# Handing every fourth drive product of two scan loops from VectorE to GpSimd

## The chip, the cores and the metric

One Trainium2 chip, and of it one core. The time is that of the device in microseconds (us). Engines are called PE (TensorE), DVE (VectorE), ACT (ScalarE), POOL (GpSimd) and SP (SyncE). Some 0.2% of the time, about 6 us, is what a measurement of this kernel can tell from no change.

## The reference

Four small layers act on four sequences of 750 steps and 64 features, of which a first convolution leaves 623. Two of them hold selective scans, and the change is in these alone. The first layer's (loop 0 below), cut to what matters, with 128 channels and 16 states:

```python
dt = softplus(u @ dt_proj + dt_proj_bias); Bm = u @ B_proj; Cm = u @ C_proj
def step(h, inp):
    dA = jnp.exp(dt_t[:, None, :] * A[None])
    dBu = (dt_t * B_t)[:, None, :] * u_t[:, :, None]     # the drive product
    h = dA * h + dBu                                      # the scan
    y = jnp.einsum('bds,bs->bd', h, C_t)                  # the read and its sum
```

The last layer (loop 3) does the same twice, forwards and on the reversed sequence ("f" and "b"):

```python
dA = jnp.exp(delta[..., None] * A)
dBx = (delta * x)[..., None] * Bp[:, :, None, :]
h = a * h + bb
y = jnp.einsum('bdn,bn->bd', h, c)
```

## The kernel before, in words

Engines run programs of their own, in an order written by hand, and wait for each other by counted semaphores. Four loops over the four sequences ("batches") follow one another; loops 0 and 3 hold the scans. A scan stage has 16 products k = 0 to 15, each a tile of 128 partitions by 744 columns (the sequence). Loop 0 has one stage of 16 in each batch, 64 in all; loop 3 has two (f, then b), 128 in all.

For product k the engines do this:

- PE broadcasts row k of the input to all partitions into a PSUM slot ("rep k"). In loop 0 that takes six matmuls (L613, three bf16 parts of the value) into one of three slots; in loop 3 two matmuls (L2289) into one of two slots. PE also broadcasts the read factors in loop 3 (L2289 too) and sums the reads ("sum k", L625 and L2298). Its order in a step is rep k, then in loop 3 the read factors of k - 1, then sum k - 3.
- ACT makes the decay k (L657, L2361) and in loop 3 copies the read factors k - 1 from PSUM (L2369). Decay k waits for scan k - 2.
- DVE multiplies rep k in place in PSUM by a tile in SBUF ("product k", L696 and L2446), and then runs scan k (L701, L2451) from the decay in SBUF and the product in PSUM. Scan k waits for read k - 2, since there are two buffers for a scan's result.
- POOL makes read k (L770, L2391), scan k times the read factors, three tiles in SBUF. In loop 0 it also has, after read k, a piece of another job in products 8 to 15 of batches 0 and 3 and in 0 to 7 of batch 2.

Before rep 3 in loop 0 and before rep 2 in loop 3 PE has a run of dummy matmuls (`pe_fill`). `Channel.put` and `get` hand out the PSUM slots in turn, with the count to wait for.

Of the kernel before, what the change touches and what calls it, by code (L numbers as in the profile page):

```python
# [30 lines left out]
ALU = mybir.AluOpType  # L31
# [21 lines left out]
DS = 16  # L53
# [34 lines left out]

PER_BATCH = dict(
    a0_decay=16, a0_read=16, a0_scanned=16, a0_summed=16, a2_probs=6, a2_probs_used=6, a3_bc=2, a3_conv=2,  # L90
    a3_delta=2, a3_dl=2, a3_split=2, a3_u=2, a3_xs=2, a3_y=2, a3b_decay=16, a3b_read=16, a3b_reads_free=16,
    a3b_scanned=16, a3b_summed=16, a3f_decay=16, a3f_read=16, a3f_reads_free=16, a3f_scanned=16, a3f_summed=16,
    f0_high=5, f0_mplaced=48, f0_parts=5, f0_probs_used=36, f0_stacked=2, f1_high=2, f1_mplaced=48,
    f1_parts=2, f1_probs_used=9, f1_rotated=2, f1_stacked=2, f1e_act=22, f1e_act_used=22, f1e_hidden=22,
# [47 lines left out]
def audio_tower(nc, x, pack, selectors, w2s, ups, out):  # L142
    ctx = ExitStack()
    with ctx:
# [54 lines left out]
        def past(name):  # L199
            return batch[0] * PER_BATCH.get(name, 1)  # L200
# [379 lines left out]

        A0 = dict(xT=F[0], u=F[1], sz=F[2], dt=F[3], Bm=F[4], Cm=F[5], t=F[6], a=F[7], y=F[8])

        def scan0_pe(pe):
            A = chan("a0_proj", singles(0, 3))
            for_next(conv_turn_pe, pe)
            pe_fill(pe, 2.2)
            pe_turn(pe, A, xn, D, "a0_normed")
            pe.wait_ge(S("a0_xT"), past("a0_xT") + 1)
            pe_project(pe, A, P("a0_xp", 0, 128), A0["xT"][0:D, :], 128)
            pe_project(pe, A, P("a0_xp", 128, 256), A0["xT"][0:D, :], 128)  # L590
            pe.wait_ge(S("a0_u"), past("a0_u") + 1)
            for n in ("a0_dt", "a0_B", "a0_C"):
                pe_project(pe, A, P(n), A0["u"], 128)
            for_next(conv_taps_pe, pe)
            pe.wait_ge(S("a0_split"), past("a0_split") + 1)
            if batch[0] == 0:
                pe.wait_ge(selectors_ready, 1)
            pe.wait_ge(A.free, A.n_put)
            R = chan("a0_rep", runs(0, 6))
            Y = chan("a0_sum", pairs(6, 8))  # L600
            n = 16 * NB
            for k in range(n + 3):
                if k < n:
                    b, g = divmod(k, 16)
                    q, r = slice(32 * (g // 4), 32 * (g // 4) + 32), g % 4
                    ps, w = R.put()
                    if k == 3:
                        pe_fill(pe, 9.3)
                    if w > 0:
                        pe.wait_ge(S("a0_scanned"), w)  # L610
                    for part in HALVES:
                        for i in range(3):
                            ins = pe.matmul(ps[:, part], selrep[q, r * 128:(r + 1) * 128],  # L613
                                            Hb[i][q, part], start=(i == 0), stop=(i == 2))
                    ins.then_inc(R.full, 1)
                if k >= 3:
                    i = k - 3
                    q, r = i % 16 // 4, i % 4
                    if i % 16 == 0:
                        y, w = Y.put()  # L620
                        if w > 0:
                            pe.wait_ge(Y.free, w)
                    pe.wait_ge(S("a0_read"), past("a0_read") + i + 1)
                    for c in range(2):
                        ins = pe.matmul(y[32 * q:32 * q + 32, c, 0:CH], P("sel_sum", 32 * r, 32 * r + 32),  # L625
                                        RC[i % 2][:, cols(c)], start=(r == 0), stop=(r == 3))
                    ins.then_inc(S("a0_summed"), 1)
                    if i % 16 == 15:
                        pe.drain().then_inc(Y.full, 1)
            pe_fill(pe, 1.6, 5)  # L630
            pe.wait_ge(S("a0_y"), past("a0_y") + 1)
            Y2 = chan("a0_out", singles(0, 4))
            pe_tokens(pe, Y2, [(A0["y"], P("a0_out"))], D)

        def scan0_act(act):
            act_table(act, ACT.Sqrt)
            for_next(conv_act, act)
            act.wait_ge(S("a0_var"), past("a0_var") + 1)
            act.activation(st_std[:, 0:T], st_var[:, 0:T], ACT.Sqrt).then_inc(S("a0_std"), 1)
            act_table(act, ACT.Silu)  # L640
            A = chan("a0_proj", None)
            act_empty(act, A, A0["xT"], D, signal="a0_xT")
            act_empty(act, A, A0["u"], 128, func=ACT.Silu, signal="a0_u")
            act_empty(act, A, A0["sz"], 128, func=ACT.Silu)
            act_table(act, ACT.Exp)
            act_empty(act, A, A0["t"], 128, bias=P("a0_dtb"))
            act_empty(act, A, A0["Bm"], 128)
            act_empty(act, A, A0["Cm"], 128, signal="a0_BC")
            softplus_act(act, A0["t"], A0["a"], "a0_sp")
            softplus_ln_act(act, A0["a"], A0["dt"], "a0_sp")  # L650
            act_table(act, ACT.Exp)
            act.wait_ge(S("a0_dt"), past("a0_dt") + 1)
            for k in range(16 * NB):
                b, g = divmod(k, 16)
                if k >= 2:
                    act.wait_ge(S("a0_scanned"), past("a0_scanned") + k - 1)
                act.activation(RA[k % 2], A0["dt"][:, b * LB:(b + 1) * LB], ACT.Exp,  # L657
                               scale=nA0[:, g:g + 1]).then_inc(S("a0_decay"), 1)
                n = 16 * batch[0] + k
                if n // UPS_PIECES != 5:  # L660
                    split_ups_act(act, n)
                if k >= 11 and (n - 3) // UPS_PIECES == 5:
                    split_ups_act(act, n - 3)
            if batch[0] == 2:
                for n in range(45, 48):
                    split_ups_act(act, n)
# [13 lines left out]
        def scan0_dve(dve):  # L680
# [11 lines left out]
            R = chan("a0_rep", None)  # L692
            for k in range(16):
                ps, w = R.get()
                dve.wait_ge(R.full, w)
                dve.tensor_tensor(ps, ps, A0["Bm"][:, :], ALU.mult)  # L696
                dve.wait_ge(S("a0_decay"), past("a0_decay") + k + 1)
                if k >= 2:
                    dve.wait_ge(S("a0_read"), past("a0_read") + k - 1)
                dve.drain()  # L700
                dve.tensor_tensor_scan(RS[k % 2][:, :], RA[k % 2][:, :], ps, 0.0, ALU.mult,  # L701
                                       ALU.add).then_inc(S("a0_scanned"), 1)
# [61 lines left out]
        def scan0_pool(pool):  # L764

            for k in range(16):
                pool.wait_ge(S("a0_scanned"), past("a0_scanned") + k + 1)
                if k >= 2:
                    pool.wait_ge(S("a0_summed"), past("a0_summed") + k - 1)
                pool.tensor_tensor(RC[k % 2][:, :], RS[k % 2][:, :], A0["Cm"][:, :], ALU.mult).then_inc(S("a0_read"), 1)  # L770
                split_ups_pool(pool, 16 * batch[0] + k)
# [1475 lines left out]
        def scan3_pe(pe):  # L2247
# [19 lines left out]
            for di, dn in enumerate("fb"):  # L2267
# [8 lines left out]
                for k in range(n + 3):  # L2276
                    for i, o, C in ((k, 0, RD), (k - 1, 16, RR)):

                        if 0 <= i < n:
                            ps, w = C.put()  # L2280
                            if C is RD and i == 2:
                                if di == 1:
                                    pe.wait_ge(S("a3_y"), past("a3_y") + 1)
                                pe_fill(pe, (9.4, 2.0)[di])
                            if w > 0:
                                pe.wait_ge(S(f"a3{dn}_scanned") if C is RD else C.free, w)
                            for c in range(2):
                                to, part = (ps[:, HALVES[c]], HALVES[c]) if C is RD else (ps[:, c, 0:CH], cols(c))
                                ins = pe.matmul(to, selbn[:, (i + o) * 128:(i + o + 1) * 128],  # L2289
# [24 lines left out]
        def scan3_act(act):  # L2314
# [38 lines left out]
            for di, dn in enumerate("fb"):  # L2353
# [3 lines left out]
                for k in range(DS + 1):  # L2357
                    if k < DS:
                        if k >= 2:
                            act.wait_ge(S(f"a3{dn}_scanned"), past(f"a3{dn}_scanned") + k - 1)  # L2360
                        act.activation(RA[k % 2][:, 0:L], Z["delta"][:, 0:L], ACT.Exp,  # L2361
                                       scale=nA3[:, di, k:k + 1]).then_inc(S(f"a3{dn}_decay"), 1)
                    if k >= 1:
                        i = k - 1
                        ps, w = RR.get()
# [17 lines left out]
        def scan3_pool(pool):  # L2383

            for dn in "fb":
                for k in range(DS):
                    pool.wait_ge(S(f"a3{dn}_scanned"), past(f"a3{dn}_scanned") + k + 1)
                    pool.wait_ge(chan(f"a3{dn}_reads", None).free, past(f"a3{dn}_reads_free") + k + 1)
                    if k >= 2:
# [3 lines left out]
        def scan3_dve(dve):  # L2393
# [35 lines left out]
            for di, dn in enumerate("fb"):  # L2429
# [11 lines left out]
                RD = chan(f"a3{dn}_drive", None)  # L2441
                fl = (lambda z: z[:, 0:L]) if di == 0 else (lambda z: z[:, L - 1::-1])
                for k in range(DS):
                    ps, w = RD.get()
                    dve.wait_ge(RD.full, w)
                    dve.tensor_tensor(ps, ps, Z["dx"], ALU.mult)  # L2446
                    dve.wait_ge(S(f"a3{dn}_decay"), past(f"a3{dn}_decay") + k + 1)
                    if k >= 2:
                        dve.wait_ge(S(f"a3{dn}_read"), past(f"a3{dn}_read") + k - 1)
# [501 lines left out]
```

## Time and profile before

| | |
|---|---|
| median of 3 runs | 3129.42 us (3124.34 to 3130.0) |
| the profiled execution's own time | 3117.19 us |
| its span, first to last instruction | 3115.3 us |
| busy: PE, DVE, ACT, POOL | 2671.2, 1854.7, 1317.5, 606.7 us |
| mean granted TensorE clock | 0.901 of full speed |

The profiled execution is 12.2 us (0.4%) under the median of the timed runs. Busy time of an engine is a mean over stages that have different limits, so for the change only the stretches of the scans count, and in them the engine that is never idle.

### The profile page before, as it was taken

Reading aid. Unit: us, or ns where it says so; the run is one execution under the profiler, and the core shown is the slowest. Engines: PE = TensorE matmul, PEld = TensorE weight load, DVE = VectorE, ACT = ScalarE, POOL = GpSimd, SP = SyncE. Lnnn points to the kernel's source line nnn. Section 1 sums busy time; section 2 is a strip of 40 time slices with the busy share of each in tenths; the row PEclk is TensorE's granted clock in tenths of the full one; section 3 lists DMA queues with packets and bytes.
Section 4 is the critical chain, followed back from the end, with each engine's and each line's share of the span. In section 5 each row is a group of like instructions: output and inputs, shape, how many; then the busy total and the mean of one; then the engine's idle time right before and its main releaser. Section 6 shows DMA issues by size and latency. Waiting matters only on the chain.

```text
span 3115.3 us, 48311 instructions
## 1 busy us (share of the span) xinstructions
PE 2671.2 (86%) x18789; PEld 1670.8 (54%) x18789; DVE 1854.7 (60%) x3260; ACT 1317.5 (42%) x2545; POOL 606.7 (19%) x463
## 2 busy tenths in 40 slices
PE   8988888878878879889889889888899787887978
PEld 5555354554554556667545445445345475654746
DVE  6777672762762753355555445346336959678595
ACT  4444315325325334232454354354405545464453
POOL 2434300000000000000031222222253504234051
PEclk9999759688688689889999899989999999999999
DMA  4000000000000000010000000000000000000000
GB/s 150 6 1 1 1 2 1 1 2 1 1 2 1 1 2 1 1 40 16 1 1 1 1 1 1 1 1 1 1 0 1 1 4 1 1 4 1 4 1 4
DMA packets 11070, 20.38 MB, mean 7 GB/s; under 512 B 9449, under 2 KB 9689, under 8 KB 9945
## 3 DMA queue, kind: packets, MB, share of 16 engines
q1 hardware_dynamic: 10840, 17.29, 1.6%
q8 instruction: 148, 2.42, 0.3%
q14 instruction: 82, 0.67, 0.1%
HBM read 16.17 MB, written 0.76 MB: 5 GB/s over the span
## 4 chain that ended last, share of the span: by engine, by line
PE 47%; DVE 21%; DVEq 9%; issue 7%; ACT 5%; ACTq 2%; PEldq 2%; POOLq 2%; POOL 2%; PEld 1%; DMA 1%; SPq 1%
PE psum L416 6%; DVEq L2450 5%; PE psum L1780 5%; DVE SCB L2451 4%; PE psum L1781 4%; PE psum L436 4%; PE psum L999 3%; DVE mx L1046 3%; PE psum L982 3%; PE psum L455 3%; PE psum L934 2%; PE psum L1714 2%; PE psum L843 1%; PE psum L427 1%; ACT FB L443 1%
## 5 line engine op out<-in xcount | busy, mean ns | idle before, releaser
L416 PE MATMUL psum<-identb 128*128 128x128 bf16 x6065 | 400.2, 233 | 22.5 <-DVEq L2406 14.4
L416 PEld LDWEIGHTS psum<-identb 128*128 128x128 bf16 x6065 | 384.4, 105 | 47.9 <-issue 25.8
L2391 POOL TENSOR_TENSOR SCB<-SCB,FB 128x744 f32<-128x744 f32 x128 | 226.5, 1770 | 472.5 <-DVE SCB L2451 448.6
L1046 DVE TENSOR_REDUCE mx<-psum 124x2 f32<-124x248 f32 (+2 forms) x360 | 253.7, 755 | 54.4 <-PE psum L941 25.1
L1841 POOL TENSOR_TENSOR weights<-sx_all 124x512 f32<-124x512 f32 x24 | 30.8, 1285 | 1270.8 <-DVE sx_all L1802 1236.6
L1033 ACT ACTIVATE SCB<-psum 124x744 f32<-124x744 f32 x360 | 216.3, 650 | 102.4 <-PE psum L985 73.9
L1844 POOL TENSOR_TENSOR weights<-weights,sx_all 124x512 f32<-124x512 f32 x144 | 162.3, 1127 | 494.3 <-DVE sx_all L1802 287.7
L934 PE MATMUL psum<-FB 96*124 96x124 bf16 (+2 forms) x720 | 196.1, 352 | 46.4 <-DVE mx L1046 36.6
L2451 DVE TENSOR_TENSOR_SCAN SCB<-SCB,psum 128x743 f32<-128x743 f32 x128 | 217.8, 1701 | 10.4 <-issue 1.3
L1781 PE MATMUL psum<-tree_w,weights 127*124 127x512 f32 x384 | 208.9, 626 | 0.0
L2298 PE MATMUL psum<-SCB,weights 128*128 128x372 f32 x512 | 182.6, 478 | 16.4 <-POOL SCB L2391 16.4
L1794 ACT ACTIVATE sx_all<-psum,weights 124x64 f32<-124x64 f32 x744 | 162.6, 328 | 62.6 <-PE psum L1781 58.2
L982 PE MATMUL psum<-FB 99*124 99x372 bf16 x720 | 162.7, 310 | 30.5 <-DMA FB<-MR 17.1
L1802 DVE TENSOR_TENSOR sx_all<-psum,weights 124x512 f32<-124x512 f32 x99 | 68.0, 690 | 170.5 <-PE psum L1781 169.1
L436 PE MATMUL psum<-FB,weights 64*128 64x372 f32 (+4 forms) x368 | 153.5, 555 | 17.0 <-ACTq L445 11.2
L402 ACT ACT_TABLE_LOAD x85 | 109.1, 1283 | 136.8 <-SPq L2700 103.0
L982 PEld LDWEIGHTS psum<-FB 99*124 99x124 bf16 x720 | 90.5, 138 | 136.9 <-ACT SCB L1033 107.7
L1071 DVE COPY tree_w<-psum 128x372 f32<-128x372 f32 x32 | 17.5, 546 | 242.5 <-PEq L1004 242.5
L934 PEld LDWEIGHTS psum<-FB 96*124 96x124 bf16 x720 | 105.9, 163 | 99.3 <-DVE mx L1046 68.7
L2289 PE MATMUL psum<-Hb,selbn 96*128 96x372 bf16 (+2 forms) x512 | 104.8, 328 | 58.1 <-DVE SCB L2451 55.9
L443 ACT ACTIVATE FB<-psum 128x372 f32<-128x372 f32 (+4 forms) x164 | 73.9, 474 | 174.3 <-PE psum L427 83.7
L770 POOL TENSOR_TENSOR SCB<-SCB,FB 128x744 f32<-128x744 f32 x64 | 112.8, 1764 | 165.0 <-DVE SCB L701 159.3
(446 smaller groups left out, 5289.2 us busy)
## 6 DMA issues: line engine op xcount, KB each, us to landing
weights<-pack_dram SPq DMA_DIRECT2D x3, 1497.0 KB, 10.7
tree_w<-selectors_dram SPq DMA_DIRECT2D x1, 2048.0 KB, 9.1
tree_w<-w2s_dram SPq DMA_DIRECT2D x1, 2048.0 KB
tree_w<-w2s_dram SPq DMA_DIRECT2D x1, 2032.0 KB
tree_w<-ups_dram SPq DMA_DIRECT2D x1, 1920.0 KB, 8.8
vtok<-x_dram SPq DMA_DIRECT2D x8, 186.0 KB
tree_w<-selectors_dram SPq DMA_DIRECT2D x1, 960.0 KB, 4.6
weights<-pack_dram SPq DMA_DIRECT2D x1, 790.0 KB, 4.3
```

The costliest lines, as they stand in the source:

```text
L416: pe.matmul(PS[:, bank, 384:512], identb[:, :], identb[:, :], start=True, stop=True)
L436: pe.matmul(ps[0:rows, 0:CH], weights, src[:, cols(c)], start=True, stop=True).then_inc(A.full, 1)
L934: ins = pe.matmul(ps[0:P0, m, 0:wd], Q6[0:96, e * NH + n, tcols(i)], K6[0:96, n, kc * CH:kc * CH + wd], start=True, stop=True)
L982: ins = pe.matmul(ps[0:P0, m, 0:wd], K6[0:99, n, tcols(j)], Q6[0:99, e * NH + n, c * CH + off:(c + 1) * CH], start=True, stop=True)
L1033: act.activation(PT[ku % 4][:, :, 0:wd], ps[0:P0, :, 0:wd], ACT.Exp).then_inc(SB.free, 1)
L1046: dve.tensor_reduce(mx[:, e, 2 * p:2 * p + 2, kc, i], ps[0:P0, :, 0:wd], AX.X, ALU.max).then_inc(SA.free, 1)
L1781: pe.matmul(ps[0:P0, :], lower[0:127, tcols(t)], W2N[0:127, 1, 512 * m:512 * m + 512], start=False, stop=True).then_inc(S("f2_full"), 1)
L1794: ins = act.activation(RING[g % 3][:, d, :], TREE_BANKS[g % 2][0:P0, d * D:(d + 1) * D], ACT.Identity, scale=TREE_X[b % 2][:, t, 8 * m + d ...
L1844: pool.tensor_tensor(part_sum, part_sum, flat, ALU.add).then_inc(S("f2_added"), 1)
L2298: ins = pe.matmul(y[:, c, 0:CH], P("ident"), RC[i % 2][:, cols(c)], start=(i == 0), stop=(i == n - 1))
L2391: pool.tensor_tensor(RC[k % 2], RS[k % 2], CS[k % 2], ALU.mult).then_inc(S(f"a3{dn}_read"), 1)
L2451: dve.tensor_tensor_scan(fl(RS[k % 2]), fl(RA[k % 2]), fl(ps), 0.0, ALU.mult, ALU.add).then_inc(S(f"a3{dn}_scanned"), 1)
```

## The change

In loop 3 products 3, 7, 11 and 15 of each stage, and in loop 0 of batches 0 to 3 products (3, 7), (3, 7, 11, 15), (11, 15) and (3, 7), are made by POOL: 32 and 10. POOL reads no PSUM here, so ACT first copies the broadcast into one tile in SBUF, `DRIVE`, one step ahead. POOL multiplies `DRIVE` in place ahead of read k - 2. DVE skips its product and runs scan k with `DRIVE` as the input that was in PSUM. In loop 3 PE's broadcasts come in another order, k = 0, 1, 3, 2, 4, 5, 7, 6 and so on, and the broadcast in the exchanged place waits for ACT's copy of the one ahead.

```diff
+        DRIVE = RB[0]
+        BY_POOL0 = [(3, 7), (3, 7, 11, 15), (11, 15), (3, 7)]
+        BY_POOL3 = (3, 7, 11, 15)
...
+            for k in range(DS):
+                if k + 1 in BY_POOL3:
+                    order += [k + 1, k]
+                elif k not in BY_POOL3:
+                    order.append(k)
...
@@ scan0_act
                                scale=nA0[:, g:g + 1]).then_inc(S("a0_decay"), 1)
+                if k + 1 in BY_POOL0[batch[0]]:
+                    R = chan("a0_rep", None)
+                    act.wait_ge(R.full, 16 * batch[0] + k + 2)
+                    act.activation(DRIVE, R.slots[(k + 1) % 3], ACT.Identity).then_inc(S("a0_copied"), 1)
@@ scan0_dve
-                dve.wait_ge(R.full, w)
-                dve.tensor_tensor(ps, ps, A0["Bm"][:, :], ALU.mult)
+                if k in BY_POOL0[batch[0]]:
+                    ps = DRIVE
+                    dve.wait_ge(S("a0_driven"), nth_drive0(k))
+                else:
+                    dve.wait_ge(R.full, w)
+                    dve.tensor_tensor(ps, ps, A0["Bm"][:, :], ALU.mult)
@@ scan0_pool
             for k in range(16):
+                if k + 2 in BY_POOL0[batch[0]]:
+                    pool.wait_ge(S("a0_copied"), nth_drive0(k + 2))
+                    pool.tensor_tensor(DRIVE, DRIVE, A0["Bm"][:, :], ALU.mult).then_inc(S("a0_driven"), 1)
                 pool.wait_ge(S("a0_scanned"), past("a0_scanned") + k + 1)
@@ scan3_pe
+                            if C is RD:
+                                i, slot, held = PLAN3[k]
+                                ps = RD.slots[slot]
...
+                                if held in BY_POOL3:
+                                    pe.wait_ge(S(f"a3{dn}_copied"), nth_drive3(held))
+                                elif held is not None:
+                                    pe.wait_ge(S(f"a3{dn}_scanned"), past(f"a3{dn}_scanned") + held + 1)
@@ scan3_act
+                    if k + 1 in BY_POOL3:
+                        RD = chan(f"a3{dn}_drive", None)
+                        at = [z[0] for z in PLAN3].index(k + 1)
+                        act.wait_ge(RD.full, DS * batch[0] + at + 1)
+                        act.activation(DRIVE, RD.slots[PLAN3[at][1]], ACT.Identity).then_inc(S(f"a3{dn}_copied"), 1)
@@ scan3_pool
+                    if k + 2 in BY_POOL3:
+                        pool.wait_ge(S(f"a3{dn}_copied"), nth_drive3(k + 2))
+                        pool.tensor_tensor(DRIVE, DRIVE, WAYS["fb".index(dn)]["dx"], ALU.mult).then_inc(S(f"a3{dn}_driven"), 1)
@@ scan3_dve
+                    if k in BY_POOL3:
+                        ps = DRIVE
+                        dve.wait_ge(S(f"a3{dn}_driven"), nth_drive3(k))
```

On POOL at the start of a stage of loop 3 (f, batch 0), the reads (L2391) stood in a row before; their waits are for ACT's copy of the read factors, for the scan and for PE's sum:

```order
305 L2391 TENSOR_TENSOR SCB<-SCB,FB 128x744 [waits iteration_over,signal10,signal13]
306 L2391 TENSOR_TENSOR SCB<-SCB,FB 128x744 [waits signal10,signal13]
307 L2391 TENSOR_TENSOR SCB<-SCB,FB 128x744 [waits signal15,signal10,signal13] x14
```

Now the drive products (L2443) stand between the reads (L2448), and wait for ACT's copy (signal14):

```order
323 L2448 TENSOR_TENSOR SCB<-SCB,FB 128x744 [waits iteration_over,signal10,signal13]
324 L2443 TENSOR_TENSOR SCB<-SCB,FB 128x744 [waits signal14]
325 L2448 TENSOR_TENSOR SCB<-SCB,FB 128x744 [waits signal10,signal13]
326 L2448 TENSOR_TENSOR SCB<-SCB,FB 128x744 [waits signal16,signal10,signal13] x3
327 L2443 TENSOR_TENSOR SCB<-SCB,FB 128x744 [waits signal14]
328 L2448 TENSOR_TENSOR SCB<-SCB,FB 128x744 [waits signal16,signal10,signal13] x4
```

Product 3 stands ahead of read 1, product 7 ahead of read 5: the read that scan k waits for is behind product k.

On DVE at the same place, before, each scan (L2451, listed as SCALAR_TENSOR_TENSOR) has a product (L2446) ahead of it:

```order
1719 L2446 TENSOR_TENSOR psum<-psum,FB 128x744 [waits signal7]
1720 L2451 SCALAR_TENSOR_TENSOR SCB<-SCB,psum 128x743 [waits signal14,signal57]
1721 L2446 TENSOR_TENSOR psum<-psum,FB 128x744 [waits signal7]
1722 L2451 SCALAR_TENSOR_TENSOR SCB<-SCB,psum 128x743 [waits signal14,signal57]
1723 L2446 TENSOR_TENSOR psum<-psum,FB 128x744 [waits signal7]
```

Now (L2508 the product, L2513 the scan) scan 3 follows scan 2 at once, and waits for a read (signal15), its decay (signal59) and the drive product (signal70):

```order
1709 L2508 TENSOR_TENSOR psum<-psum,FB 128x744 [waits signal7]
1710 L2513 SCALAR_TENSOR_TENSOR SCB<-SCB,psum 128x743 [waits signal15,signal59]
1711 L2513 SCALAR_TENSOR_TENSOR SCB<-SCB 128x743 [waits signal15,signal59,signal70]
1712 L2508 TENSOR_TENSOR psum<-psum,FB 128x744 [waits signal7]
1713 L2513 SCALAR_TENSOR_TENSOR SCB<-SCB,psum 128x743 [waits signal15,signal59]
```

One product is gone, and scan 3 has both its inputs in the SBUF tile SCB, where each other scan has one in SBUF and one in PSUM.

## Rows read from the trace of the kernel before

**Rows 1.** Groups by line and shape: busy us, mean ns of one, idle before.
```profile
L2391 POOL TENSOR_TENSOR SCB<-SCB,FB 128x744 f32<-128x744 f32 x128 | 226.5, 1770 | 472.5 <-DVE SCB L2451 448.6 <-ACT FB L2369 23.7
L2451 DVE TENSOR_TENSOR_SCAN SCB<-SCB,psum 128x743 f32<-128x743 f32 x128 | 217.8, 1701 | 10.4 <-issue 1.3
...
L701 DVE TENSOR_TENSOR_SCAN SCB<-SCB,psum 128x744 f32<-128x744 f32 x64 | 109.0, 1703 | 5.8 <-POOL SCB L770 1.3
...
L2369 ACT ACTIVATE FB<-psum 128x744 f32<-128x744 f32 x128 | 101.1, 790 | 32.1 <-PE psum L2289 32.1
...
L2446 DVE TENSOR_TENSOR psum<-psum,FB 128x744 f32<-128x744 f32 x64 | 58.8, 919 | 16.1 <-PE psum L2289 15.6
```

**Rows 2.** Timeline, loop 3, one step: start us, us, engine, instruction.
```profile
2402.12 1.70 DVE L2451 TENSOR_TENSOR_SCAN SCB<-SCB,psum 128x743 f32<-128x743 f32 x1
2403.74 0.92 DVE L2446 TENSOR_TENSOR psum<-psum,FB 128x744 f32<-128x744 f32 x1
2403.86 0.91 ACT L2361 ACTIVATE SCB<-FB,nA 128x743 f32<-128x743 f32 x1 [0.24 <-DVE SCB L2451]
...
2403.88 0.81 PE L2289 MATMUL psum<-Hb,selbn 96*128 96x512 bf16 x4 [0.55 <-DVE SCB L2451]
2403.90 1.77 POOL L2391 TENSOR_TENSOR SCB<-SCB,FB 128x744 f32<-128x744 f32 x1 [0.85 <-DVE SCB L2451]
...
2404.73 1.70 DVE L2451 TENSOR_TENSOR_SCAN SCB<-SCB,psum 128x743 f32<-128x743 f32 x1
```

**Rows 3.** Timeline, loop 3, start of stage f in batch 0, after PE's dummies.
```profile
2395.37 1.11 PE L2289 MATMUL psum<-Hb,selbn 96*128 96x512 bf16 x6
2395.89 0.94 DVE L2446 TENSOR_TENSOR psum<-psum,FB 128x744 f32<-128x744 f32 x1 [4.29 <-PE psum L2289]
...
2397.14 3.60 POOL L2391 TENSOR_TENSOR SCB<-SCB,FB 128x744 f32<-128x744 f32 x2 [6.29 <-ACT FB L2369]
...
2399.51 1.70 DVE L2451 TENSOR_TENSOR_SCAN SCB<-SCB,psum 128x743 f32<-128x743 f32 x1
```

**Rows 4.** Timeline, loop 0, batch 2: a scan that waits for a read.
```profile
237.33 1.77 POOL L770 TENSOR_TENSOR SCB<-SCB,FB 128x744 f32<-128x744 f32 x1
...
239.27 1.70 DVE L701 TENSOR_TENSOR_SCAN SCB<-SCB,psum 128x744 f32<-128x744 f32 x1 [0.33 <-POOL SCB L770]
```

**Rows 5.** Two lines' instructions: duration ns min/median/max, first and last start.
```profile
L1653 DVE SCALAR_TENSOR_TENSOR FB<-Hb,weights,FB x12: 989/990/991, 1404.1 to 3081.4; 96x744 f32<-96x744 bf16 x12
L1653 DVE SCALAR_TENSOR_TENSOR tree_w<-tree_w,weights x4: 2312/2314/2315, 2433.0 to 2997.4; 96x744 f32<-96x744 bf16 x4
...
L1844 POOL TENSOR_TENSOR weights<-weights,sx_all x144: 1088/1092/1842, 1541.4 to 2352.1; 124x512 f32<-124x512 f32 x144
```

**Rows 6.** Timeline, two places where DVE and POOL overlap.
```profile
1938.74 0.93 DVE L2129 TENSOR_TENSOR FB<-FB 128x744 f32<-128x744 f32 x1
...
1938.88 1.74 POOL L1844 TENSOR_TENSOR weights<-weights,sx_all 124x512 f32<-124x512 f32 x1 [7.21 <-ACTq L1796]
...
2432.59 1.96 POOL L2391 TENSOR_TENSOR SCB<-SCB,FB 128x744 f32<-128x744 f32 x1 [0.85 <-DVE SCB L2451]
...
2433.03 2.31 DVE L1653 SCALAR_TENSOR_TENSOR tree_w<-tree_w,weights 96x744 f32<-96x744 bf16 x1
```

**Rows 7.** Timeline, loop 0: starts of batches 0 and 1, and batch 1 later.
```profile
52.75 1.70 DVE L701 TENSOR_TENSOR_SCAN SCB<-SCB,psum 128x744 f32<-128x744 f32 x1
...
58.16 1.11 PE L613 MATMUL psum<-Hb,selrep 32*128 32x512 bf16 x6
...
137.88 1.77 POOL L770 TENSOR_TENSOR SCB<-SCB,FB 128x744 f32<-128x744 f32 x1 [40.09 <-DVE SCB L701]
...
139.92 1.11 PE L613 MATMUL psum<-Hb,selrep 32*128 32x512 bf16 x6
...
156.96 1.70 DVE L701 TENSOR_TENSOR_SCAN SCB<-SCB,psum 128x744 f32<-128x744 f32 x1
...
159.33 1.11 PE L613 MATMUL psum<-Hb,selrep 32*128 32x512 bf16 x6
```

More of the change, by code:

```diff
@@ L90 @@
     a0_decay=16, a0_read=16, a0_scanned=16, a0_summed=16, a2_probs=6, a2_probs_used=6, a3_bc=2, a3_conv=2,
-    a3_delta=2, a3_dl=2, a3_split=2, a3_u=2, a3_xs=2, a3_y=2, a3b_decay=16, a3b_read=16, a3b_reads_free=16,
+    a3_delta=2, a3_dl=2, a3_split=2, a3_u=2, a3_xs=2, a3_y=2, a3f_copied=4, a3b_copied=4, a3f_driven=4, a3b_driven=4, a3b_decay=16, a3b_read=16, a3b_reads_free=16,
     a3b_scanned=16, a3b_summed=16, a3f_decay=16, a3f_read=16, a3f_reads_free=16, a3f_scanned=16, a3f_summed=16,
@@ L581, in audio_tower, with nth_drive0, nth_drive3, drive_plan @@
         A0 = dict(xT=F[0], u=F[1], sz=F[2], dt=F[3], Bm=F[4], Cm=F[5], t=F[6], a=F[7], y=F[8])
+        DRIVE = RB[0]
+        BY_POOL0 = [(3, 7), (3, 7, 11, 15), (11, 15), (3, 7)]
+        BY_POOL3 = (3, 7, 11, 15)
+        def nth_drive0(k):
+            return sum(len(z) for z in BY_POOL0[:batch[0]]) + BY_POOL0[batch[0]].index(k) + 1
+        def nth_drive3(k):
+            return len(BY_POOL3) * batch[0] + BY_POOL3.index(k) + 1
+        def drive_plan():
+            order, held, plan = [], {0: None, 1: None}, []
+            for k in range(DS):
[3 more added lines that the diff above has]
+                    order.append(k)
+            for k in order:
+                if k + 1 in BY_POOL3:
+                    slot = [i for i in held if held[i] == k + 1][0]
+                else:
+                    slot = min(held, key=lambda i: (-1 if held[i] is None else held[i], i))
+                plan.append((k, slot, held[slot]))
+                held[slot] = k
+            return plan
+        PLAN3 = drive_plan()
         def scan0_pe(pe):
@@ L694, in scan0_dve @@
                 ps, w = R.get()
-                dve.wait_ge(R.full, w)
-                dve.tensor_tensor(ps, ps, A0["Bm"][:, :], ALU.mult)
+                if k in BY_POOL0[batch[0]]:
+                    ps = DRIVE
+                    dve.wait_ge(S("a0_driven"), nth_drive0(k))
+                else:
+                    dve.wait_ge(R.full, w)
+                    dve.tensor_tensor(ps, ps, A0["Bm"][:, :], ALU.mult)
                 dve.wait_ge(S("a0_decay"), past("a0_decay") + k + 1)
@@ L2279, in scan3_pe @@
                         if 0 <= i < n:
[L2280 to L2286, printed above, removed]
+                            if C is RD:
+                                i, slot, held = PLAN3[k]
+                                ps = RD.slots[slot]
+                                if k == 2:
+                                    if di == 1:
+                                        pe.wait_ge(S("a3_y"), past("a3_y") + 1)
+                                    pe_fill(pe, (9.4, 2.0)[di])
+                                if held in BY_POOL3:
+                                    pe.wait_ge(S(f"a3{dn}_copied"), nth_drive3(held))
+                                elif held is not None:
+                                    pe.wait_ge(S(f"a3{dn}_scanned"), past(f"a3{dn}_scanned") + held + 1)
+                            else:
+                                ps, w = C.put()
+                                if w > 0:
+                                    pe.wait_ge(C.free, w)
                             for c in range(2):
@@ L2362, in scan3_act @@
                                        scale=nA3[:, di, k:k + 1]).then_inc(S(f"a3{dn}_decay"), 1)
+                    if k + 1 in BY_POOL3:
+                        RD = chan(f"a3{dn}_drive", None)
+                        at = [z[0] for z in PLAN3].index(k + 1)
+                        act.wait_ge(RD.full, DS * batch[0] + at + 1)
+                        act.activation(DRIVE, RD.slots[PLAN3[at][1]], ACT.Identity).then_inc(S(f"a3{dn}_copied"), 1)
                     if k >= 1:
@@ L2443, in scan3_dve @@
                 for k in range(DS):
-                    ps, w = RD.get()
-                    dve.wait_ge(RD.full, w)
-                    dve.tensor_tensor(ps, ps, Z["dx"], ALU.mult)
+                    if k in BY_POOL3:
+                        ps = DRIVE
+                        dve.wait_ge(S(f"a3{dn}_driven"), nth_drive3(k))
+                    else:
+                        at = [z[0] for z in PLAN3].index(k)
+                        ps = RD.slots[PLAN3[at][1]]
+                        dve.wait_ge(RD.full, DS * batch[0] + at + 1)
+                        dve.tensor_tensor(ps, ps, Z["dx"], ALU.mult)
                     dve.wait_ge(S(f"a3{dn}_decay"), past(f"a3{dn}_decay") + k + 1)
```

## The prediction

> **What bounds the kernel now.** The change touches only the scan stages, so I read first the groups by line, then the timeline of one step, then the places where an engine waits. The groups give the size of things [rows 1]: 192 scans of 1.70 us and as many products of 0.92 us on DVE, and reads of 1.77 us on POOL. The reader is to see how little DVE is idle ahead of them (10.4 us before 128 scans, 16.1 us before 64 products, the latter by PE's dummies). One step of loop 3 [rows 2] shows why: scan 2402.12 to 2403.82, product at 2403.74, next scan at 2404.73. That is a period of 2.61 us with DVE alone on the path. ACT starts its decay 0.04 us after a scan and POOL its read 0.08 us after it, and both are through long before they are wanted: ACT works 0.91 + 0.79 us of 2.61, POOL 1.77. So a product taken off DVE can be worth something: without it, scan would follow scan by 1.70 + 0.07 = 1.77 us, and 2.61 - 1.77 = 0.84 us are saved. For 42 products that is 35 us. Whether it comes depends on what scan k then waits for.
>
> **POOL, ACT and PE in a stage of loop 3.** Take product 7 and count from the end of scan 4. ACT has the decay until 0.95 and adds the copy, 0.79 us by its other copies from PSUM [rows 1], until 1.74. That costs ACT nothing: 0.91 us of its step were free. POOL is in read 4 from 0.08 to 1.85, so it finds the copy ready. Its drive product has the shape of a read, three tiles of 128x744 in SBUF, and gets its price, 1.77 us. Back to back, two reads took 3.60 us, a gap of 0.06 [rows 3]. So drive 7 runs from 1.91 to 3.68, read 5 behind it to 5.51, read 6 to 7.34. PE's exchanged broadcast 6 begins after the copy, 1.74, and is usable 0.52 us later by [rows 3] (2395.37 to 2395.89), at about 2.3; DVE wants it at 2.53. I take nothing for that, and up to 0.3 us per product, 10 us in all, as the upper bound if PE's sum in front is not over.
>
> **DVE in the same step.** Scan 6 ends at 5.22 (two periods), and scan 7 could start at 5.29. But it needs read 5, which is now behind the drive product and ends at 5.51. A scan that waited for a read in loop 0 started 0.17 us after the read's end (239.10 to 239.27) [rows 4]. So scan 7 is let go at 5.68: 0.39 us of the 0.84 are lost to POOL's longer queue before anything else.
>
> **The two inputs in SBUF.** This is the price that decides, and the trace of before has no scan with both inputs in SBUF; its scans, one input in PSUM, take 1.701 to 1.703 us beside POOL's reads. The nearest rows are other DVE operations. The same scalar_tensor_tensor with two tensors in SBUF takes 0.99 us where POOL is idle and 2.31 us in the four places where it falls into a read [rows 5]. In one of them POOL runs 2432.59 to 2434.55 and DVE's instruction, started at 2433.03, ends at 2435.34, 0.79 us after POOL [rows 6]. So its 0.99 us of work begin only 0.20 us before POOL ends: it is held, not slowed. The other order exists too: a tensor_tensor on two SBUF tiles started 0.14 us before POOL, kept its 0.93 us, and POOL's 1.09 us became 1.74, its end 0.95 us after DVE's [rows 5, 6]. Whoever starts first goes through, and the other waits.
>
> The Trainium skill has this as a rule (SBUF — State Buffer, section Who interferes with whom): a VectorE instruction with two SBUF inputs and a GpSimd instruction that reads SBUF exclude each other for the whole instruction, and issue order decides who blocks. By that rule the 42 scans on `DRIVE` are held, which gives the sum below; by the scan rows alone, none of which was held, the sum would be that of the second rival. The trace agrees with the rule for the two operations above, and no row here shows it for a scan.
>
> The bounds for a scan are thus no hold, end at 5.68 + 1.70 = 7.38, and a hold until 0.20 us before the end of read 6, end at 7.34 - 0.20 + 1.70 = 8.84. I take the hold: the nearest rows differ from the scan in the operation alone. And POOL comes first, since read 6, its scan long done, starts 0.06 us after read 5 and DVE 0.17 us after it. Before, scan 7 ended at 3 x 2.61 = 7.83. So each product costs 1.01 us where it should save 0.84, and the next one finds the pipeline as this one did, because three plain steps let POOL catch up.
>
> **The first product of a stage.** In stage f PE's dummies end late, and broadcast 3 now takes the first place behind them. It is usable at 2395.89, copied by 2396.68, and broadcast 2 follows: product 2 starts at about 2397.2, 1.3 us later than before. Drive 3 runs from 2396.85 (0.17 us after the copy, by the other wait) to 2398.62, read 1 to 2400.45, read 2 to 2402.28, and the held scan 3 ends at 2403.78. Before it ended at 2401.21 [rows 3]: 2.57 us. Loop 3 in all: 4 stages f of 2.57 + 3 x 1.01 = 5.60, 4 stages b of 4 x 1.01 = 4.04, so 38.6 us.
>
> **Loop 0.** A broadcast takes six matmuls here. In batch 1, once PE has caught up with its dummies, one ends at 160.44, 1.78 us after the scan that frees its slot (158.66) [rows 7]. So the copy ends at 2.57, the drive product at 4.51, read 5 at 6.34, read 6 at 8.17 and the held scan at 9.67, against 7.83: 1.84 us for each of 7 products. The first ones (product 3 in batches 0, 1, 3) come behind PE's dummies: their broadcast ends 4.82 us after scan 0 in batch 0 (59.27 against 54.45) and 3.23 us in batch 1 (141.03 against 137.80, read 0 starting 0.08 after it), 3.04 and 1.45 us later than 1.78. That makes 4.88 and 3.29, and for batch 3 I take their mean, 4.1. Sum 12.9 + 12.3 = 25.2 us. What hid that lateness before was DVE's own two periods of 5.2 us; the copy and two POOL instructions now stand in that time.
>
> **Sum.** 38.6 + 25.2 = 64 us on the profiled execution's 3117.2, 3181. That one is 12.2 us under the median of the runs, so I put the 64 us on the median: 3193.
>
> **Rivals.** (1) DVE gets ahead of POOL. Then scan 7 ends at 7.38, but read 6 ends at 7.38 + 1.77 - 0.14 = 9.01 (0.14 by the rows of the tensor_tensor), and scan 8 waits until 9.18 where its product is done at 8.29: 0.44 us for each of 24 products, 1.16 for the last of 8 stages (read 15 behind read 14), and 1.6 more for 4 starts, 26 us; by the same steps 19 in loop 0. That is 3175. Against it stands 0.06 before 0.17.
>
> (2) The scan is not held. Then loop 3 wins 0.45 us for 28 products and loses 1.1 in 4 starts, -8 us; loop 0 still loses 0.38 for 7 products and 7.9 in the three starts, +10.5. That is 3132, no change to speak of. For it: no scan was ever held. Against it: those had one input in PSUM.
>
> (3) Faster: no hold, and POOL is not late. Then each product gives its 0.84 us, and the time is 3094. The point that decides is the end of read 5: it has to be 0.39 us earlier, at 5.12, which needs a drive product of some 1.4 us in place of 1.77, and in loop 0 a broadcast over 1 us earlier. Nothing in the rows gives that.
>
> **How the numbers follow.** Held with POOL first 0.76, held with DVE first 0.08, not held 0.12, full gain 0.04. The forecast is the first, 3193. The range of 3164 to 3214 holds the two cases with a hold: 3175 less the scatter of the runs below, PE's 10 us and as much again in loop 0, where a late read holds up PE's sums and so the next broadcast, above. The unheld cases, 0.16, stay outside. Faster by over 0.2%, which is 6 us: the full gain and a quarter of the unheld case, 0.07; within 0.2%: 0.05; slower: 0.88.
>
> **What would show it.** Right: the scans with both inputs in SBUF are a group of 42 of their own at about 3.2 us (5.68 to 8.84) where the others stay at 1.70; POOL's drive products and reads stay at 1.77 us; DVE is idle some 0.4 us before such a scan in loop 3 and 1.2 us in loop 0, released by a read; the period from scan 6 to scan 7 is 3.6 us in place of 2.61; ACT's 42 copies are 0.79 us each. Wrong: these scans at 1.70 us (rival 2), or POOL instructions stretched to 3 us and more beside them (rival 1). The size would be wrong if PE falls behind in loop 0, or if read k - 1 starts later than I count, so that it holds the scan longer.

## The result and the profile after

The changed kernel takes **3223.8 us** (median of 4 runs, 3215.9 to 3238.9) against 3129.7 for the kernel before beside it: ratio 1.0305, 95% interval 1.0275 to 1.0335. The forecast of 3193 and its range up to 3214 were too low. The profiled execution took 3219.3 us, its span 3217.4 us at a mean granted clock of 0.885 (before: 0.901).

Of the groups of the changed kernel by line and shape, these answer to [rows 1] (out<-in, shapes, count | busy us, mean ns | idle before in us, releasers):

```profile
L2513 DVE TENSOR_TENSOR_SCAN SCB<-SCB,psum 128x743 f32<-128x743 f32 x96 | 163.3, 1701 | 7.8 <-POOL SCB L2448 0.9
L2513 DVE TENSOR_TENSOR_SCAN SCB<-SCB 128x743 f32<-128x743 f32 x32 | 100.6, 3144 | 7.4 <-POOL SCB L2448 6.3
L739 DVE TENSOR_TENSOR_SCAN SCB<-SCB 128x744 f32<-128x744 f32 x10 | 30.8, 3079 | 33.4 <-POOL SCB L811 33.4
L2443 POOL TENSOR_TENSOR SCB<-SCB,FB 128x744 f32<-128x744 f32 x16 | 28.2, 1765 | 23.6 <-ACT SCB L2416 23.6
L2416 ACT ACTIVATE SCB<-psum 128x744 f32<-128x744 f32 x32 | 24.8, 775 | 24.1 <-PE psum L2338 24.1
```

The reader is to see the second and third rows: the 42 scans with both inputs in SBUF take 3.08 and 3.14 us in the mean, the others 1.70 as before. GpSimd's products and ScalarE's copies cost about what was forecast, 1.76 us for 1.77 and 0.78 for 0.79.

The timeline of the changed kernel around step 7 of the first stage f, which answers to [rows 2] (start, us, engine, line; in brackets the idle time before and its releaser):

```profile
2451.88 1.76 POOL L2443 TENSOR_TENSOR SCB<-SCB,FB 128x744 f32<-128x744 f32 x1
...
2453.59 1.70 DVE L2513 TENSOR_TENSOR_SCAN SCB<-SCB,psum 128x743 f32<-128x743 f32 x1
2453.60 3.53 POOL L2448 TENSOR_TENSOR SCB<-SCB,FB 128x744 f32<-128x744 f32 x2
...
2455.55 3.14 DVE L2513 TENSOR_TENSOR_SCAN SCB<-SCB 128x743 f32<-128x743 f32 x1 [0.26 <-POOL SCB L2448]
```

The drive product, reads 5 and 6 behind it, and scan 7, let go 0.26 us late by read 5 and ended (2458.69) 1.56 us after read 6 (2457.13). From scan end to scan end that is 3.40 us where before it was 2.61: the forecast mechanism, at 0.79 us in place of 1.01.

In other steps of the same kind there is something the prediction did not have. The timeline of the changed kernel in the first stage b:

```profile
2510.32 1.03 PE L2338 MATMUL psum<-Hb,selbn 96*128 96x512 bf16 x4 [2.54 <-DVE SCB L2513]
2511.15 2.69 PE L2347 MATMUL psum<-SCB,weights 128*128 128x372 f32 x4
...
2514.42 0.94 DVE L2508 TENSOR_TENSOR psum<-psum,tree_w 128x744 f32<-128x744 f32 x1 [1.55 <-PE psum L2338]
...
2517.22 3.31 DVE L2513 TENSOR_TENSOR_SCAN SCB<-SCB 128x743 f32<-128x743 f32 x1
```

PE has nothing to do for 2.54 us: the exchanged broadcast 7 waits for scan 4, which the held scan 3 made late, and broadcast 5, which in the new order needs scan 2 and not scan 3, is already done. Then its sum of four matmuls takes 2.69 us; at the full clock it takes 1.41. The granted clock is 1.00 from 2508.0 to 2510.3, 0.50 from 2511.2 to 2513.7 and 1.00 again from 2514.6 to 2516.0. The exchanged broadcast 6 behind it comes late, and product 6 waits 1.55 us for it. The step took 4.26 us instead of 2.61, and the hold comes on top. Of the 23 idle times of 2.48 to 2.64 us ahead of broadcasts 7, 11 and 15, 12 were followed by such a late step, of 3.51 to 4.27 us. In loop 0 the same happens and lasts longer, since PE is nearly full there (before, it was busy for 36.7 of 39.2 us in batch 0). Batch 0:

```profile
65.38 1.44 PE L655 MATMUL psum<-SCB,weights 128*32 128x372 f32 x4 [2.02 <-POOL SCB L811]
66.75 2.01 PE L643 MATMUL psum<-Hb,selrep 32*128 32x512 bf16 x6
68.69 2.69 PE L655 MATMUL psum<-SCB,weights 128*32 128x372 f32 x4
...
77.86 2.69 PE L655 MATMUL psum<-SCB,weights 128*32 128x372 f32 x4
77.97 0.79 ACT L692 ACTIVATE SCB<-psum 128x744 f32<-128x744 f32 x1 [5.81 <-PE psum L643]
...
82.51 3.08 DVE L739 TENSOR_TENSOR_SCAN SCB<-SCB 128x744 f32<-128x744 f32 x1 [6.08 <-POOL SCB L811]
```

PE falls to matmuls of nearly twice the time and stays there until 80.5 (granted clock 0.50 from 68.7 to 80.4); the copy for step 7 waits 5.81 us for its broadcast, and scan 7 begins 6.08 us late. Scan 6 to scan 7 took 9.16 us. Busy time by stretch of the changed kernel, for the four batches of loop 0 (the last number but two is the granted clock):

```profile
54.40:104.80 50.40, 44.59 (x232) 17.68 (x230) 39.15 (x29) 19.30 (x26) 33.78 (x22) 0.86 0.00 1
148.90:205.10 56.20, 48.17 (x204) 17.12 (x202) 40.30 (x27) 25.39 (x36) 32.93 (x19) 0.77 0.00 0
248.00:292.40 44.40, 37.35 (x204) 14.92 (x200) 39.14 (x29) 19.71 (x26) 38.64 (x25) 1.00 0.00 1
331.10:376.90 45.80, 38.23 (x184) 14.24 (x181) 39.15 (x29) 20.18 (x26) 33.76 (x22) 0.93 0.00 1
```

Before, the clock was 1.00 in all four. Here it is a mixture of 1.00 and 0.50, of 2.4 and 1.2 GHz, and the batches with the lowest clock are the longest.

From the end of scan 0 to the end of scan 15, summed over its stages, in the profiled executions (the rest is the span less both loops):

| us | loop 0 | loop 3 | rest |
|---|---|---|---|
| before | 157.7 | 330.0 | 2627.7 |
| changed | 196.7 (+39.0) | 378.2 (+48.2) | 2642.5 (+14.9) |
| forecast | +25.2 | +38.6 | 0 |

Each row is one execution. Seven other executions of the kernel before took 3117.2 to 3137.4 us, and the profiled one, at 3117.2, is as short as the shortest. It lies 12.2 us under its median and that of the changed kernel 4.6 under its own, so that by my estimate some 8 of the 14.9 us in the rest can be this scatter.

### The profile page after: what moved, and what is told of

Read it like the earlier page. It is cut to its first block, busy times and chain, and to the rows that moved or that the text cites. A ratio compares the mean times of both kernels' runs of the same rounds, so it can differ in the third digit from the quotient of the medians.

```text
span 3217.4 us, 48353 instructions
## 1 busy us (share of the span) xinstructions
PE 2726.0 (85%) x18789; PEld 1682.8 (52%) x18789; DVE 1880.2 (58%) x3218; ACT 1341.0 (42%) x2587; POOL 677.2 (21%) x505
## 4 chain that ended last, share of the span: by engine, by line
PE 49%; DVE 20%; issue 8%; DVEq 6%; ACT 6%; POOL 5%; ACTq 2%; POOLq 2%; PEldq 1%; PEld 1%; DMA 1%; SPq 1%
PE psum L416 6%; PE psum L1821 4%; PE psum L436 4%; PE psum L1822 4%; DVE mx L1087 4%; PE psum L1040 3%; DVE SCB L2513 3%; PE psum L1023 3%; PE psum L455 3%; DVEq L2512 2%; POOL SCB L2448 2%; PE psum L1755 2%; PE psum L975 2%; PE psum L884 2%; POOL SCB L811 1%
## 5 line engine op out<-in xcount | busy, mean ns | idle before, releaser
L2448 POOL TENSOR_TENSOR SCB<-SCB,FB 128x744 f32<-128x744 f32 x128 | 227.0, 1775 | 451.4 <-DVE SCB L2513 423.6
L2347 PE MATMUL psum<-SCB,weights 128*128 128x372 f32 x512 | 206.5, 530 | 33.5 <-POOL SCB L2448 33.5
L2338 PE MATMUL psum<-Hb,selbn 96*128 96x372 bf16 (+2 forms) x512 | 114.3, 340 | 71.8 <-DVE SCB L2513 61.3
L2513 DVE TENSOR_TENSOR_SCAN SCB<-SCB,psum 128x743 f32<-128x743 f32 x96 | 163.3, 1701 | 7.8 <-POOL SCB L2448 0.9
L2347 PEld LDWEIGHTS psum<-SCB,weights 128*128 128x128 f32 x512 | 100.5, 208 | 94.3 <-POOL SCB L2448 50.6
```

Of the source, the lines that this page charges most:

```text
L2347: ins = pe.matmul(y[:, c, 0:CH], P("ident"), RC[i % 2][:, cols(c)], start=(i == 0), stop=(i == n - 1))
L2448: pool.tensor_tensor(RC[k % 2], RS[k % 2], CS[k % 2], ALU.mult).then_inc(S(f"a3{dn}_read"), 1)
L2513: dve.tensor_tensor_scan(fl(RS[k % 2]), fl(RA[k % 2]), fl(ps), 0.0, ALU.mult, ALU.add).then_inc(S(f"a3{dn}_scanned"), 1)
```

## The experiments

Theory A: two scan inputs in SBUF exclude GpSimd's read, and the idle time that this gives PE lets its clock fall. The times below are medians, the ratios are to runs of the kernel before on the same chip.

**PE kept at work in the holds.** To the changed kernel (`zb` is a block of zeros, added to sums that stay open):

```
+ zero_fill: pe.matmul(to, identb, zb, start=False, stop=False)  # 17 per us
  loop 0, ahead of the wait for a0_read of i:
+     if i + 2 in BY_POOL0[batch[0]]: zero_fill(pe, 1.4, y[32*q:32*q+32, 1, 0:128])
  loop 3, ahead of the wait for the slot:
+     if k in (6, 10, 14): zero_fill(pe, 2.0, y[:, 1, 0:128])
```

> The changed kernel, with TensorE kept at work where it idles in the holds: products with a block of zeros (2.0 us of them in loop 3 ahead of the broadcasts of steps 7, 11 and 15, 1.4 us in loop 0 ahead of the sum that waits behind GpSimd's drive product), added to sums that they don't change. Theory A (hold and clock: each GpSimd product costs about 0.8 us by the hold, and the idle of TensorE in the hold lets its clock fall to the lower level, which makes the next exchanged broadcast late): the held scans stay at 3.1 us, the steps of 3.6 to 4.3 us before a held scan in loop 3 go back to 2.61, sums of four matmuls stay at 1.4 us, and the kernel falls by 25 to 45 us, to 3180-3200. Rival B (the late broadcasts come from the order of the queues alone): the steps stay late whatever the clock, 3215-3235 or, by the added work, more.

3183.8 us, ratio 1.0188 (1.0151 to 1.0225): by the ratios some 37 us less than the changed kernel, with more work on PE. The timeline of a stage b of this kernel:

```profile
2497.47 2.06 PE L422 MATMUL psum<-zb,identb 128*128 128x128 bf16 x34
...
2500.17 0.81 PE L2348 MATMUL psum<-Hb,selbn 96*128 96x512 bf16 x4 [0.64 <-DVE SCB L2523]
2500.81 1.41 PE L2357 MATMUL psum<-SCB,weights 128*128 128x372 f32 x4
...
2505.60 3.12 DVE L2523 TENSOR_TENSOR_SCAN SCB<-SCB 128x743 f32<-128x743 f32 x1 [0.28 <-POOL SCB L2458]
```

The fill stands where PE idled, the sum behind it takes 1.41 us, and the scan is held as ever. In seven of the eight stages of loop 3 all plain steps between held ones took 2.61 us and the held ones 3.40 (but for the start of stage f, as in the changed kernel); in the last stage one took 3.96. Loop 3 falls to 362.6 us, loop 0 to 186.5 at a granted clock of 0.99 to 1.00. A's clock half is shown, and B falls.

**The hold taken away.** To the changed kernel: ScalarE writes the decay of those steps into PSUM.

```
- act.activation(RA[k % 2][:, 0:L], Z["delta"][:, 0:L], ACT.Exp, ...)
+ to = chan(f"a3{dn}_drive", None).slots[1] if k in BY_POOL3 else RA[k % 2]
+ act.activation(to[:, 0:L], Z["delta"][:, 0:L], ACT.Exp, ...)
  (the scan reads it there; loop 0 the same with R.slots[k % 3], after the wait
   for the copy; drive_plan: slot 1 holds steps 1, 5, 9, 13 and these decays,
   which PE overwrites after their scan, slot 0 the rest)
```

> The changed kernel, with the decay of each step whose product GpSimd makes put in PSUM by ScalarE (in the broadcast's place), so that its scan has one input in SBUF and one in PSUM as all others do; two slots of loop 3 change their order for it. Everything else is as in the changed kernel. Theory A: no scan is held, all take 1.70 us, the steps with GpSimd's product come near or under 2.61 us, and the time is 3125-3155 (what is left is the late first products of the loops). Rival C (the scan is long because GpSimd's drive product came just before, or because of the order of the queues, wherever the decay lies): scans of those steps stay at 3.1 us, 3205-3235.

3173.3 us, ratio 1.0153 (1.0125 to 1.018). Its groups by line:

```profile
L2515 DVE TENSOR_TENSOR_SCAN SCB<-psum,SCB 128x743 f32<-128x743 f32 x32 | 54.5, 1704 | 9.3 <-POOL SCB L2450 9.3
L740 DVE TENSOR_TENSOR_SCAN SCB<-psum,SCB 128x744 f32<-128x744 f32 x10 | 17.1, 1707 | 34.2 <-POOL SCB L812 34.2
```

All 42 scans are back at 1.70 us, though GpSimd's product, ScalarE's copy and the order of the queues are as in the changed kernel and only the slots differ: the place of the decay made the hold, and C falls. The Trainium skill (SBUF — State Buffer, section Who interferes with whom) says that a VectorE instruction with at most one SBUF input, outside the modes that use both of its ports, does not contend with GpSimd; by that rule these scans keep their 1.70 us, and the trace agrees. Loop 3 took 317.8 us, 12 less than before. The time expected was too low for two reasons. Loop 0 kept 35.8 of its 39 us: its products come late without a hold too, and its clock fell again (0.77 to 0.93 in three batches). And the rest of the program took 2659.2 us in this profile, 31.6 more than before, which the expectation had not counted.

**The hold alone.** To the kernel before, in loop 3:

```
+ to = RB[0] if k in (3, 7, 11, 15) else ps
- dve.tensor_tensor(ps, ps, Z["dx"], ALU.mult)
+ dve.tensor_tensor(to, ps, Z["dx"], ALU.mult)
+ ps = to
```

> The kernel before, with one edit in loop 3: VectorE itself writes the product of steps 3, 7, 11 and 15 into SBUF instead of back into PSUM. No copy by ScalarE, no product by GpSimd, no other order. Theory A: these 32 scans have both inputs in SBUF and wait for GpSimd's read of the step before, which runs until about 1.85 us after the scan before: their steps take about 3.35 us instead of 2.61, 32 times 0.75 is 24 us, to 3150-3160, and up to 20 us more if TensorE's clock falls in these holds as well. Rival C: nothing is held, as GpSimd makes no product: 3124-3134.

3166.6 us, ratio 1.0131 (1.0103 to 1.016). Timeline of its first stage f:

```profile
2414.87 0.91 DVE L2447 TENSOR_TENSOR SCB<-psum,FB 128x744 f32<-128x744 f32 x1
...
2415.03 1.77 POOL L2391 TENSOR_TENSOR SCB<-SCB,FB 128x744 f32<-128x744 f32 x1 [0.84 <-DVE SCB L2453]
...
2415.85 2.51 DVE L2453 TENSOR_TENSOR_SCAN SCB<-SCB 128x743 f32<-128x743 f32 x1
...
2418.42 0.81 PE L2289 MATMUL psum<-Hb,selbn 96*128 96x512 bf16 x4 [1.35 <-DVE SCB L2453]
2419.06 1.41 PE L2298 MATMUL psum<-SCB,weights 128*128 128x372 f32 x4
```

With no product on GpSimd the scan starts 0.82 us into its read and ends 1.56 us after the read, as above. Loop 3 takes 27.5 us longer than before, in steps of 3.41 us for 2.61, and C falls. The kernel as a whole took 41 us more than before, and its time is 7 us above the upper end of what was expected from the holds alone; in the profile 3.3 us of the increase stand in loop 0 and some 13 in the rest, where this run changes nothing. PE idles 1.35 us here, without the exchange of broadcasts, and its sum behind stays at 1.41 in every stage of loop 3. In the run without the hold, where the broadcasts are exchanged, it idles 1.17 us and the sum stays at 1.41 too. So neither the hold nor the exchange by itself cost the clock in loop 3; both together made the idle time of 2.5 us, and behind that the clock was down.

**One loop at a time.** `BY_POOL0` emptied (loop 3 alone), and `BY_POOL3` emptied (loop 0 alone):

> The changed kernel with its part in loop 0 undone: the scans of the first loop are as before, those of the last loop as changed. By the two traces loop 0 lost 39 us between its first and last scans and loop 3 48: if the losses add up, this kernel stands 45 to 60 us above the kernel before, at 3175-3190. If the rest of the program lost 13 us because of loop 0 (by the clock or by what is carried on), it is at the lower end.

> The changed kernel with its part in loop 3 undone: loop 0 as changed, loop 3 as before. Theory A: loop 0 loses its 36 to 39 us between first and last scans, most of it by late first products and by TensorE at its lower clock, and the kernel stands 25 to 45 us above the kernel before (3150-3172). Rival: the loss of loop 0 is made up in the code between the loops, since that waits for other things: within 10 us of the kernel before.

Loop 3 alone: 3198.8 us, 1.0232 (1.02 to 1.0263). Loop 0 alone: 3185.2, 1.0181 (1.015 to 1.0211). Both stand higher than expected, and together they make 134 us where the whole change made 94. The loops themselves nearly add up (378.8 us for loop 3 in the one, 203.8 for loop 0 in the other); what does not is the rest, 2658.5 and 2653.4 us against 2642.5 in the changed kernel. That is code which none of them touches, and each number is one execution's: the seven of the kernel before lie 20 us apart. Here is one and the same row of 16 matmuls ahead of the last stage f, in the kernel before and, in the second fence, with loop 3 alone:

```profile
2927.54 5.26 PE L436 MATMUL psum<-FB,weights 64*128 64x372 f32 x16 [1.01 <-ACTq L445]
```

```profile
2993.83 8.47 PE L436 MATMUL psum<-FB,weights 64*128 64x372 f32 x16 [1.02 <-ACTq L445]
```

The idle time ahead is the same and the matmuls differ by the clock, 1.00 in the one and 0.61 in the mean of the other. What decided for the one or the other is not to be seen in these rows.

**Untouched code, started later.** To the kernel before, at the end of loop 0 in each batch, six additions (and in a second kernel three) into an unused place: `dve.drain(); dve.tensor_tensor(RB[0], A0["u"], A0["u"], ALU.add)`.

> The kernel before with six additions of 0.9 us each put on VectorE at the end of loop 0 in each of the four batches; they go to an unused place and change nothing else. It asks whether code that is not touched keeps its time when it starts later. If it does, the time rises by 4 times 6 us, to 3145-3152, and all stretches between the scans last as before but for these. Theory D (the granted clock of untouched stretches changes with their moment): the rest differs by 5 us or more in one direction or the other, with other granted clocks in the same code.

> The kernel before with three additions on VectorE at the end of loop 0 in each batch instead of six; the run with six showed 6.5 us more in each of these gaps, so that this one is 13 us above the kernel before (3138) if untouched code keeps its time. Theory D: other stretches of the program change by several us each, with another granted clock in them, and the sum is off by 5 us or more.

Six: 3157.8 us against 3124.7, 1.0101 (1.0068 to 1.0135), 33 us for 26 added (6.5 in each gap between two batches' scans), above the 3145 to 3152 of a plain shift. Three: 3149.8 against 3137.4, 1.0036 (1.0019 to 1.0054), 12.4 for the 13 expected. Both sums stay within their uncertainty of a plain shift. Single stretches move: the 89.1 to 89.4 us from the end of one batch's last scan in loop 3 to the end of the next one's first became 95.0, 89.6, 94.4 and 95.4, 95.8, 95.0. D holds for stretches and is not shown for the sum.

**A version that gains.** The form without the hold, in loop 3 alone, with steps 3, 7, 11, 15; then without step 3 in stage f; then with steps 7, 11, 15 alone:

> No product of GpSimd in loop 0, and in loop 3 the form without the hold (the decays of steps 3, 7, 11 and 15 in PSUM). By the trace of the run without the hold, the eight stages of loop 3 take 318 us between first and last scan against 330 in the kernel before. Theory A: the time falls by 8 to 16 us, to 3110-3118. Rival D (the code between the loops, which is the same, took 20 us longer in that run and in the run with loop 3 alone because its moments or the end of loop 3 put TensorE at the lower clock more often): 3120-3140.

> As the run before it, without the product of step 3 in stage f, where the first exchange costs more (8.38 and 2.15 us for two steps) than it saves (7.01 and 2.61 in the kernel before). Theory A: 0.9 us per batch better than the run before it, so 11 to 20 us under the kernel before, 3106-3115. Rival D: 3115-3140, by the clock elsewhere.

> As the run without step 3 in stage f, and without it in stage b as well: GpSimd makes the products of steps 7, 11 and 15 only, without the hold. By the periods of that run (36.7 to 37.4 us in stage b) the stages of loop 3 take the same within 2 us, 315 in all, 15 less than in the kernel before. If the rest of the program took the same time in every kernel, the time is that of the run before within 2 us, 3117-3121. Theory D (the granted clock of code that isn't touched differs with its moment): the loops agree, and the rest differs by 5 us or more from one kernel to the other, 3105-3130.

3128.1 us, 1.0002 (0.9985 to 1.002); 3119.0, 0.9967 (0.9952 to 0.9981); 3111.3 against 3137.4, **0.9926 (0.9903 to 0.9949)**. The first two came out in rival D's ranges and above A's, the third under the 3117 of an unchanged rest and in D's range. The last is faster than both kernels. Its timeline at step 7:

```profile
2411.16 1.76 POOL L2445 TENSOR_TENSOR SCB<-SCB,FB 128x744 f32<-128x744 f32 x1
...
2412.88 1.70 DVE L2515 TENSOR_TENSOR_SCAN SCB<-SCB,psum 128x743 f32<-128x743 f32 x1
2412.88 3.54 POOL L2450 TENSOR_TENSOR SCB<-SCB,FB 128x744 f32<-128x744 f32 x2
...
2414.64 0.81 PE L2339 MATMUL psum<-Hb,selbn 96*128 96x512 bf16 x4 [1.17 <-DVE SCB L2515]
2414.84 1.71 DVE L2515 TENSOR_TENSOR_SCAN SCB<-psum,SCB 128x743 f32<-128x743 f32 x1 [0.26 <-POOL SCB L2450]
2415.28 1.41 PE L2348 MATMUL psum<-SCB,weights 128*128 128x372 f32 x4
```

Scan to scan 1.97 us instead of 2.61: of the 0.84 that a product is worth 0.64 come, and PE idles 1.17 us, with a sum of 1.41 behind. Both loops together took 476.2, 477.3 and 476.6 us in the three kernels, against 487.7 before, so their scans explain about 11 us of gain in each. The ratios differ all the same, by 0.76% or some 24 us from the first to the last, with 2650.8, 2643.7 and 2630.8 us of untouched rest in the profiles (the last on another chip than the first two). The first one's gain went there. Of the last one's gain, some 23 us, the scans explain 11; where the other 12 came from no run shows.

## Why the prediction was wrong

**The hold**, the step with the highest stake, was right: both inputs in SBUF, GpSimd first, the end of read k - 1 sets the end of the scan, 1.56 us after it where 1.50 was worked out. Taking the decay out of SBUF ended it. Its size was high: 0.79 us per product in loop 3 for 1.01. The gap of 0.06 us between GpSimd instructions, taken from one pair, is not there in these: two reads took 3.53 us, not 3.60, and the drive product began 0.1 us earlier than counted. The first product of stage f cost 2.28 us in batch 0 (8.36 + 3.54 against 7.01 + 2.61) for 2.57.

**PE's exchanged broadcast** is the step that failed: "I take nothing for that, and up to 0.3 us per product, 10 us in all". It was priced at PE's speed of before. PE's idle time in a step with a hold, 2.5 us where by the trace of before it had been 0.55, was never worked out, and so neither its clock. The late broadcasts cost 0.9 to 1.7 us in 12 steps of loop 3, 16.8 us in all, and in loop 0 up to 5.3 us in a step (9.49 us, against 4.21 in the same step with PE kept at work). Keeping PE at work gave back 15.6 us in loop 3 and 10.2 in loop 0, and some 37 us in the kernel's time; the loops account for 25.8 of these, and where the others lie one profile of each kernel doesn't settle. The Trainium skill (TensorE: Matmul & The Clock Gate, section HAM oscillation — how this bites in real kernels) describes such a case for waits on a DMA: a wait between groups of matmuls sends the clock back to its lower rate, so that the next group starts slow. For the waits on a scan here the trace agrees in 12 of the 23 cases of loop 3.

**Loop 0** came out at 39.0 us for 25.2. The three first products cost 4.7, 3.1 and 2.1 us, less than the forecast 4.9, 3.3 and 4.1; the seven others, at 1.84 each in the forecast, cost 1.6 to 6.9. With PE kept at work loop 0 costs 28.8, and a product in its middle mostly 1.61 us (4.22 against 2.61): the term for the middle was near. What the prediction named as the danger, that PE falls behind in loop 0, is what happened, by the clock, which it did not name.

**The sum.** With PE at work the change costs 58 us by the medians (3183.8 against 3125.7) for the 64 of the forecast. In the scans of the profiles that is 32.6 us in loop 3 for 38.6 and 28.8 in loop 0 for 25.2, so that the close sum is in part luck, as the errors have opposite signs. The mechanism of the hold was right, that of PE was not: the term put at nothing is TensorE's clock, some 37 us.

**The rivals.** DVE first (1) does occur, once, in step 3 of the last stage b. In the changed kernel's timeline:

```profile
3115.07 1.71 DVE L2513 TENSOR_TENSOR_SCAN SCB<-SCB 128x743 f32<-128x743 f32 x1 [0.26 <-POOL SCB L2448]
3115.32 4.74 POOL L2448 TENSOR_TENSOR SCB<-SCB,FB 128x744 f32<-128x744 f32 x2 [0.44 <-PE psum L2347]
```

A read that waited for a late sum lets the scan start 0.25 us ahead; now the scan keeps 1.71 us and the two reads take 4.74 instead of 3.53. The two steps took 1.96 and 3.42 us, 0.16 more than before, where the rival counted 0.44; it is one case. The unheld scan (2) and the full gain (3) did not come in the changed kernel. What (2) gave for loop 3 if nothing is held, -8 us, was -12.2 in the run without the hold, whose slots differ.

**Open** stays the rest of the program, 14.9 us longer in the one profile (some 8 of it perhaps scatter) and different by 20 us between kernels whose loops take the same. Its stretches ran at other clocks; what decides that no run here tells, and none tells whether the change bears on it.

## What to carry to other kernels

Before work moves from VectorE to GpSimd, look at which memory each later VectorE instruction then reads: one input kept in PSUM made the difference between 3.40 and 1.97 us per step. When a change makes an engine wait, work out how long TensorE then has nothing to do and look for rows at its lower clock; a fill of useless matmuls in that place gave back more than a third of this loss by the medians. Where the gain is under one per cent, compare the changed stretches first and the whole time second, since untouched code differed by 20 us, 0.6%, between profiles of kernels whose changed stretches took the same time.

## What the runs showed of the hardware

A scan keeps the exclusion in both directions: held 1.4 us by a read that came first, holding reads by 1.2 us where it came first. With the decay in PSUM the scan keeps its 1.70 us beside the same reads. After TensorE had idled some 2.5 us its sum took 2.04 to 2.69 us in 12 of 23 cases (2.69 at a granted clock of 0.50) and 1.41 in the others, and after 1.35 us, in the run with the hold alone, always 1.41. The same 16 matmuls behind the same 1.0 us of idle time took 5.26 us in one kernel, at a granted clock of 1.00, and 8.47 in another, at 0.61.
